# A mixture-of-experts kernel: GpSimd waits for an accumulation one step later, and issues the gather before it places slots

### Which function is being tuned?

```python
logits = x @ router_w                      # 32 experts, 8 are picked per token
# groups are masked, then top-k, weights normalised and scaled by 2.5
xs = jnp.repeat(x, K, axis=0)[sort_idx]    # token rows sorted by expert
gate = jax.lax.ragged_dot(xs, w_gate, group_sizes)
up = jax.lax.ragged_dot(xs, w_up, group_sizes)
down = jax.lax.ragged_dot(jax.nn.silu(gate) * up, w_down, group_sizes)
routed = (down[unsort].reshape(T, K, H) * tkw[..., None]).sum(axis=1)
shared = jax.nn.silu(x @ sw_gate) * (x @ sw_up) @ sw_down
out = x + routed + shared                  # x here: after the first half
```

### What was edited?

In the loop over tiles, the step now waits for the accumulation of tile t-2 and loads `idx_s` for tile t just before it issues the accumulation of tile t-1; it no longer waits behind the issue. The placing of slots, which stood ahead of the step, is called inside it: behind the gather and the load of `idx_g`, ahead of that wait. At the end the last wait for an accumulation stands before the last `scatter`, and two loads of `idx_s` that nothing used are gone.

```diff
-            def tile_step(it, n):
+            def tile_step(it, n, meanwhile=None):
...
                     load_idx(idx_g[0], it * 2 + 4, s_idx_g[0])
+                if meanwhile is not None:
+                    meanwhile()
+                added(it, n)
+                if not isinstance(t, int) or t > 1:
+                    load_idx(idx_s[n], t, s_idx_s[n])
                 if not isinstance(t, int) or t > 0:
                     scatter(it, n)
+
+            def added(it, n):
+
+                after(pool, s_add[n], it * 16)
+                pool.sem_inc(s_passed)
 
             def scatter(it, n):
                 m = 1 - n
                 pool.wait_ge(s_y, it * 4 + 2 * n)
-                if n == 0:
-                    after(pool, s_add[0], it * 16)
-                else:
-                    after(pool, s_add[1], it * 16)
                 pool.sem_inc(s_passed)
                 pool.indirect_dma_start(out=out[:, :], out_offset=bass.IndirectOffsetOnAxis(ap=idx_s[m][:, 0:1].bitcast(U32), axis=0),
                                         in_=row_out_t[m], in_offset=None, compute_op=ALU.add).then_inc(s_add[m], 16)
-                pool.wait_ge(s_add[m], it * 16 + 16 * n)
-                pool.sem_inc(s_passed)
-                load_idx(idx_s[m], it * 2 + (n + 1), s_idx_s[m])
...
             with pool.Fori(0, TT // 2) as i:
-                for h in range(2):
+                def place(h):
                     after(pool, s_slot_st, i * (32 * TOPK) + h * (16 * TOPK))
...
-                    tile_step(i + first, h)
+
+                for h in range(2):
+                    tile_step(i + first, h, lambda: place(h))
...
+            added(pairs, 0)
             scatter(pairs, 0)
```

More of the change, by code:

```diff
@@ L475, in _ @@
                         tile_step(it, n)
+            added(pairs, 0)
             scatter(pairs, 0)
-            for s, more in ((s_add[0], 0), (s_add[1], 0), (s_idx_g[0], 32), (s_idx_g[1], 16), (s_idx_s[0], 16), (s_idx_s[1], 16), (s_gath[0], 16), (s_gath[1], 16)):
+            for s, more in ((s_add[0], 0), (s_add[1], 0), (s_idx_g[0], 32), (s_idx_g[1], 16), (s_idx_s[0], 0), (s_idx_s[1], 0), (s_gath[0], 16), (s_gath[1], 16)):
                 pool.wait_ge(s, pairs * 16 + more)
```

### Where does the old version spend its time?

How to read it: one execution, slowest core, us unless ns; L and a number is a source line. 1 busy time by engine, 2 the same in 40 slices (tenths; PEclk the granted TensorE clock), 3 DMA queues, 4 the chain that set the end, 5 groups by cost and what they waited for, 6 DMA issues and landing times.

```text
span 7031.1 us, 101076 instructions
## 1 busy us (share of the span) xinstructions
PE 6519.9 (93%) x30883; PEld 5419.1 (77%) x30885; DVE 2122.5 (30%) x3479; ACT 1952.2 (28%) x3474; POOL 1879.5 (27%) x1907
## 2 busy tenths in 40 slices
PE   0666799988989999999999999999999999999998
PEld 0555678777778888888888888888888888888887
DVE  2777863511112221223222222132222323233121
ACT  2344432112112222223222223232232323233221
POOL 1433322255542222222222222222222222222221
PEclk9877899999999999999999999999999999999999
DMA  1122242223223343434333334343444435344232
GB/s 57 71 73 72 78 138 60 51 52 86 48 58 95 83 96 72 96 96 131 96 96 94 94 96 116 75 120 87 114 109 105 131 81 158 96 131 131 60 60 54
DMA packets 235017, 635.56 MB, mean 90 GB/s; under 512 B 45454, under 2 KB 45456, under 8 KB 234960
## 3 DMA queue, kind: packets, MB, share of 16 engines
q0 software_dynamic: 135888, 387.30, 25.7%
q1 hardware_dynamic: 99072, 247.62, 10.3%
HBM read 424.46 MB, written 210.34 MB: 90 GB/s over the span
## 4 chain that ended last, share of the span: by engine, by line
PE 78%; issue 8%; POOL 5%; DVE 4%; DMA 3%; ACT 1%; POOLq 0%; DVEq 0%; ACTq 0%
PE bank L1025 24%; PE bank L1027 24%; PE bank L1026 24%; PE bank L1020 4%; POOL slots L464 3%; DMA out_dram<-row_out,idx_s 3%; PE bank L1130 2%; ACT w_hi L499 1%; DVE w_raw L661 1%; DVE w_lo L679 1%; POOL w_raw L365 0%; POOL scr L394 0%; PE bank L1049 0%; DVE w_raw L747 0%; DVE amax L742 0%
## 5 line engine op out<-in xcount | busy, mean ns | idle before, releaser
L1025 PE MATMUL bank<-w_hi,xT_hi 128*128 128x512 f32 x5856 | 2343.2, 400 | 152.4 <-DVE xT_lo L765 143.1
L1027 PE MATMUL bank<-w_hi,xT_lo 128*128 128x512 f32 x5856 | 2302.4, 393 | 0.0
L1026 PE MATMUL bank<-w_lo,xT_hi 128*128 128x512 f32 x5856 | 2299.1, 393 | 0.0
L1025 PEld LDWEIGHTS bank<-w_hi,xT_hi 128*128 128x128 f32 x5856 | 1113.8, 190 | 381.5 <-DVE xT_lo L765 98.0
L1027 PEld LDWEIGHTS bank<-w_hi,xT_lo 128*128 128x128 f32 x5856 | 1111.7, 190 | 239.6
L1026 PEld LDWEIGHTS bank<-w_lo,xT_hi 128*128 128x128 f32 x5856 | 1115.3, 190 | 220.8
L422 POOL DMA_INDIRECT out_dram<-row_out,idx_s x334 | 543.5, 1627 | 2276.4 <-ACT row_out L585 2190.6
L1025 PE MATMUL bank<-w_hi,hT_hi 128*128 128x512 f32 x2672 | 1077.0, 403 | 5.9 <-issue 5.9
L1026 PE MATMUL bank<-w_lo,hT_hi 128*128 128x512 f32 x2672 | 1047.7, 392 | 0.0
L1027 PE MATMUL bank<-w_hi,hT_lo 128*128 128x512 f32 x2672 | 1047.5, 392 | 0.0
L804 DVE TENSOR_TENSOR hid<-bank,silu 128x512 f32<-128x512 f32 x334 | 230.5, 690 | 2559.8 <-PE bank L1027 2559.7
(11 more groups left out here) (174 smaller groups left out, 3999.6 us busy)
## 6 DMA issues: line engine op xcount, KB each, us to landing
w_raw<-in_L_ffn_w_gate_dram SPq DMA_DIRECT2D x32, 2048.0 KB, 9.6
w_raw<-in_L_ffn_w_up_dram SPq DMA_DIRECT2D x32, 2048.0 KB, 12.0
w_raw<-in_L_ffn_w_down_dram SPq DMA_DIRECT2D x32, 2048.0 KB, 7.9
tokens<-scr POOLq DMA_DIRECT2D x33, 512.0 KB, 4.2
w_raw<-in_ctx_dram SPq DMA_DIRECT2D x32, 512.0 KB, 4.4
w_raw<-in_x_dram SPq DMA_DIRECT2D x32, 512.0 KB, 3.5
out_dram<-row_out POOLq DMA_DIRECT2D x32, 512.0 KB, 2.9
idx_g<-slots POOLq DMA_DIRECT2D x337, 1.0 KB, 3.5
```

The costliest lines, as they stand in the source:

```text
L1025: pe.matmul(dst, xs[0], ws[0], start=first, stop=False)
L1026: pe.matmul(dst, xs[0], ws[1], start=False, stop=False)
L1027: return pe.matmul(dst, xs[1], ws[0], start=False, stop=last)
```

### What were the times without the change?

| | before |
|---|---|
| time of the profiled execution | 7032.61 us |
| its span | 7031.1 us |
| TensorE busy | 6519.9 us (93%) |
| GpSimd busy | 1879.5 us (27%) |
| TensorE busy in 1300 to 1400 us | 100.00 us, granted clock 1.00 |
| TensorE busy in 1400 to 1500 us | 85.73 us, granted clock 0.93 |
| TensorE busy in 1700 to 1800 us | 89.80 us, granted clock 0.95 |
| TensorE busy in 1900 to 2000 us | 88.06 us, granted clock 0.98 |
| TensorE busy in 3000 to 4000 us | 1000.00 us, granted clock 1.00 |
| TensorE's idle time that ended with a gather, 1450 to 2050 us | 67.0 us, 29 times |

### Did it help?

New time over old: 0.9848, so faster.

| | before | after |
|---|---|---|
| median time | 7030.0 us (4 runs, 7022.52 to 7030.64) | 6920.42 us (4 runs, 6919.38 to 6927.06) |
| ratio | | 0.9848, 95% interval 0.9833 to 0.9864 |
| span of the profiled execution | 7031.1 us | 6917.8 us |
| TensorE busy | 6519.9 us | 6484.8 us |
| GpSimd busy | 1879.5 us | 1883.1 us |

The change gained 110 us. GpSimd did the same work; TensorE was busy 35 us less and waited less, and most of both comes from the stage that places slots. Here is TensorE's busy time in stretches of the kernel after. The columns are the stretch and its length, busy us of TensorE and of its weight loads, of VectorE, ScalarE and GpSimd, then granted clock, DMA share and GB/s.

The account below looks back on a forecast made before the run. TensorE was taken to bound nearly the whole tile loop, GpSimd the 32 slot-placing steps. Gains of 99 us there and about 3 us at the end gave 7030 - 102 = 6928 us, range 6918 to 6950.

Parts of the forecast that it names:

- Only the slot stage counts.: Steps placing no slots: GpSimd idles 7.7 to 8.0 us for row_out, hiding its 5.4 us wait; removing that gives nothing.
- GpSimd's step falls to 15.4 us.: In the 32 slot-placing steps, GpSimd's step drops from 20.4 us by the 5 us wait, below TensorE's 17.8 us.
- The gain is 32 x (20.9 - 17.8) = 99 us, with 3 us at the end, 102 us in all.: The 32 slot-placing steps go from a mean 20.9 us to TensorE's 17.8; the end adds about 3 us.
- The end loses an unused index load, 3 us.: At the kernel's end, an unused index load behind the last accumulation goes, saving about 3 us.
- The 99 us agree with 78 us of TensorE's idle time plus some 25 us for the lower clock.: Cross-check over 1400 to 2100 us: TensorE's 78 us idle plus some 25 us for granted clock 0.93 to 0.98.
- The strongest way to the other side: Slot-placing steps stay at 20.4 to 20.9 us, time about 7027 us; chance of a result within 0.2%: 0.03.

### Why was the prediction right?

The main cause, stated outright: in the 32 steps that place slots, GpSimd was the bound. Its step took 20.4 us, 5 us of them a wait for the accumulation that it had just issued, while TensorE needs 17.7 us for a tile. Moving that wait to the next accumulation brought GpSimd's own step to 15.6 to 15.8 us, and TensorE set the pace again. With the wait put back in those 32 steps alone the kernel took 7009.08 us, 89 us more than the changed kernel, and with the wait put back everywhere else 6921.09 us. In the same comparison the kernel before took 7023.44 us. The changed kernel's 6920.42 us are from an earlier comparison, in which the kernel before took 7030.0 us.

- **"Only the slot stage counts."** Right. In the other steps the wait was hidden within GpSimd's idle time for ScalarE's row_out. The idle time only moved there, from 5.4 + 8.0 us to 3.4 + 10.1 us a step.
- **"GpSimd's step falls to 15.4 us."** Right within 0.4 us. The first steps of the stage, in which GpSimd waits for nothing, took 15.6 and 15.8 us.
- **"The gain is 32 x (20.9 - 17.8) = 99 us, with 3 us at the end, 102 us in all."** The measured medians are 110 us apart in the first comparison. The same kernel before had a median of 7023.44 us in 13 later runs, 103 us above the 6920.42 us. In the two traces 7.1 us of the 113.3 us had come in the first half, which the change doesn't touch, and 106.2 us are left for the change. So the sum was good to some 4 us, and most of the distance from the forecast 6928 us to 6920.42 us is no part of the mechanism.
- **That it came so close is in part luck, since two terms that it left out nearly cancel.** First, it charged TensorE with the excess of all 32 steps. With the wait put back in them, 32 x (20.7 - 17.7) would be some 98 us, but only 88 to 89 us came back. That fits TensorE's lead at the start: it waited for nothing until 1450 us, three steps into the stage. Second, the means ran from placing to placing and missed the head of the stage. In the kernel before, the store and load of the tile tables delayed GpSimd, and then eight slot writes stood ahead of the first gather as well. With the gather first and the wait kept, the kernel was 14 us (6 to 20) faster than before, and 17.9 us from a fixed routing operation of VectorE, ahead of the stage, to the end of the traces. The two gains are no sum of independent parts: with the wait moved and the slot writes left ahead of the gather the kernel took 6920.38 us, all of the gain. Once GpSimd's step is the shorter one, it catches up with any late start.
- **"The end loses an unused index load, 3 us."** Wrong. From the start of the last matmul to the end of the span it was 7031.1 - 7015.53 = 15.6 us before and 6917.8 - 6902.30 = 15.5 us after. The load had stood on the chain that ended last, at 7025.48 us, and taking it off bought nothing: from the landing of the last accumulation to the end it took 6.4 us with the load and 7.4 us without. What fills that time, the trace doesn't show.
- **"The 99 us agree with 78 us of TensorE's idle time plus some 25 us for the lower clock."** Right. From the routing operation ahead of the stage on, TensorE was idle 77.8 us less and, for the same matmuls, busy 28.4 us less, while its granted clock in the stage rose from 0.93 to 0.98 up to 1.00 once it had no pauses there. This is not an extra gain: it is in the 20.9 us per step already.
- **The strongest way to the other side: slot writes land late behind the accumulation, and the next copy into the staging tile waits some 5 us for them.** It didn't come. One such wait is listed, 1.6 us, from 1400 to 1940 us of the kernel after.

That the wait costs by the length of GpSimd's step is borne out by the kernel before with its wait in place and four of the eight slot writes left out: its step was 17.7 us and its time 6919.99 us, the whole gain.

The Trainium skill, DMA: Bandwidth & Descriptors, "Anatomy of one DMA — SWDGE (gpsimd) path", puts most of a GpSimd DMA's fixed cost into the completion, not into the setup. The traces go with that as far as they reach: the accumulation takes GpSimd 1.6 us to issue and lands about 6.1 us after its issue began, and an engine that waits right behind its own issue stood idle some 5 us each time. How much of the rest is moving data and how much completion, they don't show. The same section fits 2.0 us plus bytes / 436e3, an estimate of 3.2 us for 512 KB. The slot writes of 1 KB landed in 2.1 us, near its constant. The accumulation of 512 KB took 6.1 us, so here the measurement decides, and waiting for this accumulation cost more than the formula says.

### What carries over to other kernels?

A wait behind a DMA's own issue is free as long as the issuing engine has idle time later in the same step, so look for the stages in which that idle time is gone, not for the share of busy time over the whole run. Here the wait cost some 89 us in 32 of the 334 steps and nothing in the others. Compare the engine's step without the wait with the step of the engine that should set the pace: once it is shorter, further reordering brings nothing (6920.38 us against 6920.42), and another way to shorten it, fewer writes, gains the same (6919.99 us). Take the means of such a stage from before its first step, since a stage bound by one engine also pays for that engine's late start.

### What was not expected of the hardware?

- A gather issued 0.3 us behind the end of an accumulation's issue lands later than one issued 10 us or more after it. From 1400 to 1950 us of the kernel after, the views of DMA issues give a median of 5.7 us to landing, where the kernel before had 4.0 us; the index load behind it took 4.9 us instead of 3.2 us. With the slot writes put back ahead of the gather, which then comes 13 us behind the accumulation, both are back at 4.0 and 3.2 us. The extra is hidden, since TensorE needs the rows a step later.
- The two staging copies on GpSimd took 0.26 us each where they followed the issue of a gather and of an index load, 0.20 us in the kernel before, where they followed an index load and the accumulation had landed, and 0.81 us right behind an accumulation's issue (with the slot writes put back ahead of the gather and the wait moved). None of it lengthened the step of 17.7 us.
